# Turning and capping of counted blocks over two following blocks, and exponentials before the last capping

**Profiler page.** One profiled execution on the slowest core, in us unless ns is written; L12 is line 12 of the kernel. 1 busy time (PEld: TensorE's weight loads), 2 busy tenths in 40 slices (PEclk: granted clock), 3 DMA queues, 4 the chain that ended last, 5 costly groups with the idle time before them and its releaser, 6 DMA issues. The chain is left out here.

```text
span 5462.5 us, 75047 instructions
## 1 busy us (share of the span) xinstructions
PE 3594.6 (66%) x24417; PEld 2874.0 (53%) x24418; DVE 2740.9 (50%) x4426; ACT 1434.3 (26%) x2398; POOL 2711.9 (50%) x2029
## 2 busy tenths in 40 slices
PE   2399897898778978787878867200000014999998
PEld 1266675666556656565655655200000014999998
DVE  7366565565555645565555545574565316114303
ACT  0001233344445445455545545300000000000000
POOL 5788888788677877777777766000000150000000
PEclk9655555555555555555555555555555556999999
DMA  4234778898888888878787887423332222788886
GB/s 116 55 104 122 133 160 157 157 181 168 154 172 177 195 169 170 193 187 186 182 177 180 183 173 172 142 119 124 124 126 122 98 54 94 262 292 293 292 290 196
DMA packets 953422, 908.30 MB, mean 166 GB/s; under 512 B 739765, under 2 KB 826837, under 8 KB 948209
## 3 DMA queue, kind: packets, MB, share of 16 engines
q1 hardware_dynamic: 146059, 504.37, 28.6%
q10 hardware_dynamic: 671742, 288.90, 26.6%
q0 software_dynamic: 135472, 112.82, 10.7%
HBM read 558.46 MB, written 267.02 MB: 151 GB/s over the span
## 5 line engine op out<-in xcount | busy, mean ns | idle before, releaser
L441 POOL DMA_INDIRECT rows_mem<-node_projections,gidx x1600 | 2346.9, 1467 | 471.7 <-issue 432.3
L1240 PE MATMUL ps<-w_edge,feats 64*125 64x128 f32 x3200 | 1258.4, 495 | 123.5 <-DVE rows_mem L654 120.8
L1241 PE MATMUL ps<-wq,feats 128*125 128x64 f32 x3200 | 1088.4, 442 | 0.0
L1240 PEld LDWEIGHTS ps<-w_edge,feats 64*125 64x125 f32 x3200 | 784.6, 304 | 388.6 <-issue 160.8
L1241 PEld LDWEIGHTS ps<-wq,feats 128*125 128x125 f32 x3200 | 788.4, 308 | 362.2 <-issue 362.2
L1260 PE MATMUL ps<-count_mem 128*128 128x196 f16 x3136 | 605.5, 369 | 483.1 <-ACT ps L1032 465.3
L651 DVE TENSOR_TENSOR rows_mem<-ps,rows_mem 125x256 f32<-125x256 f32 x400 | 168.6, 422 | 1348.4 <-PE ps L1241 1094.0
L1027 ACT ACTIVATE count_mem<-ps,sixteen 128x392 f16<-128x392 f32 x784 | 451.8, 576 | 1324.6 <-PE ps L1260 966.9
L1260 PEld LDWEIGHTS ps<-count_mem 128*128 128x128 f16 x3136 | 457.7, 150 | 556.8 <-issue 525.7
L667 DVE TENSOR_TENSOR count_mem<-turned_lists,key_no 128x1568 f16<-128x1568 f16 x392 | 699.0, 1783 | 55.6 <-PE ps L1260 55.6
L1279 PE MATMUL ps<-ident,seg 125*65 125x125 f32 x1 | 0.5, 471 | 815.8 <-DVEq L759 815.8
(11 more groups left out here) (223 smaller groups left out, 2455.6 us busy)
## 6 DMA issues: line engine op xcount, KB each, us to landing
ring<-capped_counts SPq DMA_DIRECT2D x245, 784.0 KB, 4.5
feats<-in_edge_q SPq DMA_DIRECT2D x200, 500.0 KB, 5.1
counts_to_turn<-count_mem ACTq DMA_DIRECT2D x49, 1568.0 KB, 16.1
messages<-msg_mem SPq DMA_DIRECT2D x200, 253.9 KB
seg<-messages SPq DMA_DIRECT2D x20, 2539.1 KB
running_sums<-seg ACTq DMA_DIRECT2D x20, 2539.1 KB
feats<-in_edge_k SPq DMA_DIRECT2D x200, 250.0 KB, 4.8
capped_counts_turned<-count_mem ACTq DMA_DIRECT2D x49, 784.0 KB, 7.0
```

The costliest lines, as they stand in the source:

```text
L441: gp.indirect_dma_start(gat[:, u, j, :], None, table, bass.IndirectOffsetOnAxis(ap=gidx[:, u, j:j + 1], axis=0), bounds_check=last_node, o ...
L1240: pe.matmul(o[:, 0:2 * DIM], kf[h * DIM:(h + 1) * DIM, u, c * ROWS:(c + 1) * ROWS], w_edge[h * DIM:(h + 1) * DIM, :], start=True, stop=True)
L1241: m = pe.matmul(o[:, 2 * DIM:3 * DIM], qf[:, u, t * ROWS:(t + 1) * ROWS], wq[:, :], start=True, stop=True)
```

**Old kernel.**

| what | value |
| --- | --- |
| median of 3 runs | 5501.24 us (5470.59 to 5509.41) |
| profiled execution: own time, span | 5464.3 us, 5462.5 us |
| TensorE busy in the span | 3594.6 us, 66% |
| VectorE busy | 2740.9 us, 50% |
| ScalarE busy | 1434.3 us, 26% |
| GpSimd busy | 2711.9 us, 50% |

**Computes.**

```python
src_h = h[src]
se = jnp.concatenate([src_h, eh], axis=-1)
msg = leaky_relu(se @ W_msg, 0.01)
q = jnp.concatenate([qrh, qeh], axis=-1) @ W_q / 8
k = se @ W_k
att = jnp.sum(q * k, axis=-1)
e = jnp.exp(att - segment_max(att, dst)[dst])
agg = segment_sum((e / segment_sum(e, dst)[dst])[..., None] * msg, dst)
...
# layers 2 to 4: sums over the edges, scaled by degrees, for example
m = deg_inv_sqrt[row][:, None] * x[col]
x = segment_sum(m, row, num_segments=n) * deg_inv_sqrt[:, None]
```

**Change tried.** In the block loop, j counts the 16 pairs of the block being counted. Before, the block before it was capped as stored at j = 0 to 6, turned by the transposing load at j = 4, and its turned form capped at j = 9 to 15. After, the block before is turned at j = 8 and capped as stored at j = 9 to 15; the turned form of the block two before is capped at j = 0 to 6 and stored at j = 7. The DRAM buffer for turning is doubled. The exponentials stand between the block loop and what is left of the last two blocks, and the message loads wait for `built`, which is signalled after that rest.

```diff
-    turning = nc.dram_tensor("counts_to_turn", [PADDED, LANES], F16, kind="Internal").ap()
+    turning = nc.dram_tensor("counts_to_turn", [2, PADDED, LANES], F16, kind="Internal").ap()
...
-        CAP_AT, TURN_AT = 9, 4
+        TURN_AT = BLOCK_PAIRS - PIECES - 1
...
                 sp.wait_ge(msg_out[u], 16 * ITERS)
+            sp.wait_ge(built, 1)
             def load_messages(i, first):
...
-            sp.wait_ge(built, 1)
             for u in range(RING):
                 sp.wait_ge(seg_in[u], 16 * (RUNS // RING))
...
-                    if not first:
-                        after(j, b - 1, before, to, views, raw)
+                    if before > 1:
+                        cap_turned(j, b - 2, to, views, raw)
+                    if before:
+                        cap_caught(j, b - 1, 1 - s, to, views, raw)
...
-                sc.dma_start(turning.rearrange("(h l) c -> l h c", l=LANES), caught[:, s, :, :]).then_inc(to.caught_out, 16)
+                sc.dma_start(turning[s, :, :].rearrange("(h l) c -> l h c", l=LANES), caught[:, s, :, :]).then_inc(to.caught_out, 16)
+            def cap_caught(j, b, s, to, views, raw):
+                caught, turned, capped_t = views[0][:, s, :, :].rearrange("p h c -> p (h c)"), views[1], views[4]
+                if j == TURN_AT:
+                    sc.wait_ge(to.caught_out, (b + 1) * 16)
...
+                    sc.dma_start(turned, turning[s, :, :], transpose=True).then_inc(to.turned_in, 16)
...
+                cols = slice((j - TURN_AT - 1) * PIECE, (j - TURN_AT) * PIECE)
+                ins = sc.activation(capped_t[:, cols], caught[:, cols], ACT.Relu, bias=sixteen[:, 0:1], scale=-1.0, saturate=False)
+                if j == BLOCK_PAIRS - 1:
+                    ins.then_inc(to.t_ready, 1)
+                    sc.wait_ge(to.t_ready, b + 1)
+                    sc.dma_start(counts8_t[bass.ds(b, 1), :, :].rearrange("a p c -> (a p) c"), capped_t.bitcast(F16)).then_inc(to.t_out, 16)
+            def cap_turned(j, b, to, views, raw):
+                turned, capped_c = views[1], views[5]
+                if j == 0:
+                    sc.wait_ge(to.turned_in, (b + 1) * 16)
...
+                if j < PIECES:
+                    cols = slice(j * PIECE, (j + 1) * PIECE)
+                    ins = sc.activation(capped_c[:, cols], turned[:, cols], ACT.Relu, bias=sixteen[:, 0:1], scale=-1.0, saturate=False)
...
+                else:
+                    sc.wait_ge(to.c_ready, b + 1)
+                    sc.dma_start(counts8[:, bass.ds(b // GRP, 1), :, bass.ds(b % GRP, 1), :].rearrange("g a p k c -> (a p) g (k c)"),
+                                 capped_c.bitcast(F16).rearrange("p (g c) -> p g c", g=GRP)).then_inc(to.c_out, 16)
...
-                catch(0, 0, to, views, raw, first=True)
-                with sc.Fori(0, BLOCKS // 2) as i:
+                for b in range(3):
+                    catch(b, b % 2, to, views, raw, before=b)
+                with sc.Fori(0, (BLOCKS - 3) // 2) as i:
...
+            def catch_rest(to, views, raw):
                 for j in range(BLOCK_PAIRS):
-                    after(j, BLOCKS - 1, last, to, views, raw)
+                    cap_turned(j, BLOCKS - 2, to, views, raw)
+                    cap_caught(j, BLOCKS - 1, 0, to, views, raw)
+                for j in range(BLOCK_PAIRS):
+                    cap_turned(j, BLOCKS - 1, to, views, raw)
...
                 sc.nop().then_inc(built, 1)
...
             catch_all(count, first_views, False)
             sc.wait_ge(exp_in, 1)
             sc.activation(exp_w, seg_f, ACT.Exp).then_inc(exp_done, 2)
+            catch_rest(count, first_views, False)
```

More of the change, by code:

```diff
@@ L1012, in _, with catch @@
                 sc.activation(proj[:, 4 * q:4 * q + w, :], ps[:, q % 2, 0:w * 2 * DIM].rearrange("p (b f) -> p b f", f=2 * DIM), ACT.Copy).then_inc(proj_act, 1)
-            def catch(b, s, to, views, raw, first=False):
-                caught, turned, _, _, capped_t, capped_c = views
-                before = caught[:, 1 - s, :, :].rearrange("p h c -> p (h c)")
+            def catch(b, s, to, views, raw, before=2):
+                caught = views[0]
                 _, needs = nc.values_load_multi_w_load_instructions(
@@ L1035, in catch @@
                     sc.dma_start(counts[bass.ds(b, 1), :, 1, :].rearrange("a p c -> (a p) c"), caught[:, s, :, :].rearrange("p h c -> p (h c)")).then_inc(to.t_out, 16)
-                sc.dma_start(turning.rearrange("(h l) c -> l h c", l=LANES), caught[:, s, :, :]).then_inc(to.caught_out, 16)
-            def after(j, b, caught, to, views, raw):
-                _, turned, _, _, capped_t, capped_c = views
+                sc.dma_start(turning[s, :, :].rearrange("(h l) c -> l h c", l=LANES), caught[:, s, :, :]).then_inc(to.caught_out, 16)
+            def cap_caught(j, b, s, to, views, raw):
+                caught, turned, capped_t = views[0][:, s, :, :].rearrange("p h c -> p (h c)"), views[1], views[4]
                 if j == TURN_AT:
@@ L1051, in after @@
                     sc.wait_ge(to.t_out, (b + 1) * 16)
-                if raw:
+                if raw or j <= TURN_AT:
+                    return
+                if j == TURN_AT + 1:
+                    sc.wait_ge(to.t_out, (b + 1) * 16)
+                    sc.nop().then_inc(to.begun, 1)
+                cols = slice((j - TURN_AT - 1) * PIECE, (j - TURN_AT) * PIECE)
+                ins = sc.activation(capped_t[:, cols], caught[:, cols], ACT.Relu, bias=sixteen[:, 0:1], scale=-1.0, saturate=False)
@@ new lines, in cap_caught @@
+                if j == BLOCK_PAIRS - 1:
[6 more added lines that the diff above has]
+                    sc.wait_ge(to.turned_in, (b + 1) * 16)
+                    if raw:
+                        sc.dma_start(counts[bass.ds(b, 1), :, 0, :].rearrange("a p c -> (a p) c"), turned).then_inc(to.c_out, 16)
+                    else:
+                        sc.wait_ge(to.c_out, (b + 1) * 16)
+                        sc.nop().then_inc(to.begun, 1)
+                if raw or j > PIECES:
@@ L1053, in after @@
                     return
                 if j < PIECES:
-                    if j == 0:
-                        sc.wait_ge(to.t_out, (b + 1) * 16)
-                        sc.nop().then_inc(to.begun, 1)
                     cols = slice(j * PIECE, (j + 1) * PIECE)
-                    ins = sc.activation(capped_t[:, cols], caught[:, cols], ACT.Relu, bias=sixteen[:, 0:1], scale=-1.0, saturate=False)
+                    ins = sc.activation(capped_c[:, cols], turned[:, cols], ACT.Relu, bias=sixteen[:, 0:1], scale=-1.0, saturate=False)
@@ L1060, in after @@
                     if j == PIECES - 1:
[L1061 to L1072, removed]
@@ L1073, in after @@
                         ins.then_inc(to.c_ready, 1)
-                        sc.wait_ge(to.c_ready, b + 1)
-                        sc.dma_start(counts8[:, bass.ds(b // GRP, 1), :, bass.ds(b % GRP, 1), :].rearrange("g a p k c -> (a p) g (k c)"),
-                                     capped_c.bitcast(F16).rearrange("p (g c) -> p g c", g=GRP)).then_inc(to.c_out, 16)
+                else:
+                    sc.wait_ge(to.c_ready, b + 1)
+                    sc.dma_start(counts8[:, bass.ds(b // GRP, 1), :, bass.ds(b % GRP, 1), :].rearrange("g a p k c -> (a p) g (k c)"),
+                                 capped_c.bitcast(F16).rearrange("p (g c) -> p g c", g=GRP)).then_inc(to.c_out, 16)
@@ L1081, in catch_all @@
                     sc.nop().then_inc(to.t_out, 16)
-                catch(0, 0, to, views, raw, first=True)
-                with sc.Fori(0, BLOCKS // 2) as i:
+                for b in range(3):
+                    catch(b, b % 2, to, views, raw, before=b)
+                with sc.Fori(0, (BLOCKS - 3) // 2) as i:
                     for k in range(2):
-                        catch(2 * i + 1 + k, 1 - k, to, views, raw)
-                last = views[0][:, 0, :, :].rearrange("p h c -> p (h c)")
+                        catch(2 * i + 3 + k, 1 - k, to, views, raw)
+            def catch_rest(to, views, raw):
                 for j in range(BLOCK_PAIRS):
-                    after(j, BLOCKS - 1, last, to, views, raw)
+                    cap_turned(j, BLOCKS - 2, to, views, raw)
+                    cap_caught(j, BLOCKS - 1, 0, to, views, raw)
+                for j in range(BLOCK_PAIRS):
+                    cap_turned(j, BLOCKS - 1, to, views, raw)
                 sc.wait_ge(to.c_out, 16 * (BLOCKS + 1))
@@ L1177, in _ @@
                 catch_all(recount, again_views, True)
+                catch_rest(recount, again_views, True)
                 first_hop(1)
```

**Effect.** Change in run time: +3.5%.

The change makes the kernel slower: 5675.61 us (median of 4 runs, 5666.17 to 5704.19) against 5485.91 us before (the three runs given above and the profiled one), a ratio of 1.0354 (95% interval 1.0289 to 1.0418). The profiled execution after has a span of 5681.1 us, 218.6 us more than before.

A forecast was written before the change was run, and what follows sets the result against it. The prediction took GpSimd's 254.7 us wait for VectorE as the edge phase's limit on gains, with TensorE waiting for ScalarE behind it. It summed 5501 - 100 + 30 to about 5430 us, range 5365 to 5505 us.

The forecast's parts named there:

- What bounds the phase: Edge phase: GpSimd's 254.7 us wait for VectorE caps the gain; TensorE's 465.3 us wait for ScalarE reaches it only indirectly.
- Spreading the two stops: Block loop: nine pairs instead of four between ScalarE's stops gain 2 to 2.5 us in some 45 blocks, about 100 us.
- The number of activations, stores and transposes stays.: Block loop: the change leaves these counts as they were; no time was added for them.
- The end of the phase: After the block loop: exponentials first, remaining cappings, transpose and store after; first message load about 30 us later, unhidden.
- 4 us earlier: After the block loop: the exponentials themselves start about 4 us earlier than before.
- The other side: Late blocks bound by ScalarE's total work, early by gathers: 15 us recovered, tail costs 35, 5520 us; no separate chance given.

**Why the prediction was wrong.**

**Main cause.** The change issues the store of the capped turned counts (784 KB, in pieces of 896 bytes) about 0.6 us ahead of the transposing load, on the same queue. That load (the turning load) reads the stored counts back turned, once for each block of 128 nodes. It then keeps ScalarE from its next instruction for 19.2 us on average instead of 12.4 us, and TensorE waits for ScalarE. With that store moved behind the load, and nothing else changed, the kernel took 5371.3 us instead of 5675.6 us; with only that store moved ahead of the load in the kernel before, it took 5782.4 us instead of 5486 us.

**What bounds the phase.** It was said that TensorE waits for ScalarE to clear a bank, and that this reaches the time only through GpSimd's waits for VectorE. The sizes agree. Against the kernel before, GpSimd's wait rose from 254.7 to 439.1 us in the changed kernel while the edge phase grew by 192.4 us; it fell to 145.3 us, and the phase by 99 us, with the store moved behind the load; it rose to 580.6 us, and the phase by 330 us, with the store put ahead of the load in the old order.

**Spreading the two stops.** It was said that nine window pairs in place of four between ScalarE's two stops of a block, the one behind the store to the DRAM buffer and the one at the turning load, would give about 100 us back. With the change made but the capped store behind the load, the phase ended at 3360.4 us where the kernel before had 3459.6 us, 99 us earlier. By the medians it is more: 115 us of the whole time, with about 23 us lost at the end. So the term was about right in size; in the changed kernel it was overrun. Its reason, that two stops close together add up, is not shown by itself: in the same comparison ScalarE's stops at the load shrank by 609.8 - 556.6 = 53 us in total, and the 50.0 us of waits for turned counts went.

**The step that failed: "The number of activations, stores and transposes stays."** So the forecast said, and its sum then put the change in length of the stop at the turning load at nothing, without a reason; it had read one such stop, of 10.23 us. The number did stay; the length didn't: it went from 12.4 to 19.2 us on average. In the new order of the work the store just ahead makes it 19.2 us instead of 11.6 us, and that costs 304 us of the time. The diff showed the store and the load next to each other, at window pairs 7 and 8 of a block, and the timeline before showed no other DMA of ScalarE issued within the 11.5 us ahead of any turning load. The sum should have asked what the load's 6 to 35 us depended on, as they varied sixfold in the kernel before. The excess is not hidden by ScalarE's idle time either: between the kernel with the store behind the load and the changed kernel, ScalarE's stops differ by 922.6 - 556.6 = 366 us and the phase by 292 us.

**The end of the phase.** About 30 us were forecast for doing the exponentials first and the last capping behind them. From VectorE's last instruction before the exponentials to the first message load it took 36.9 us instead of 10.5 us, 26.4 us more. With the exponentials put back behind the capping it took 15.1 us. This term was right within 4 us. The exponentials were forecast to come 4 us earlier; counted from the start of VectorE's last instruction they came 7.0 us earlier (2.0 us behind it instead of 9.0 us), as the 4.06 us that the forecast read was only the last of what held them up.

**The other side.** The forecast named 5520 us for the case that moving the stop recovers little. The measured time, 5675.6 us, went past that too, since this case also kept the stop at its length.

**What the queue's window means.** The Trainium skill, in "Perfetto Trace Analysis", section "What 'DMA-bound' means", says of an issuing engine's slices that the profiled window is descriptor generation, not data movement. The traces agree that the window is not the data's time: in the kernel with the store moved behind, the load held the queue for a median of 7.3 us and landed after 15.0 us. But its length depends on what was issued just before, with a median of 19.3 us in the changed kernel, where the store stands ahead, and so is no fixed cost of the instruction. In "DMA: Bandwidth & Descriptors", section "Issuing engines are not separate DMA queues", it says that time on the sequencer to initiate a DMA is usually small relative to the DMA itself; here the store in 256-byte rows stopped ScalarE for 8.5 us and landed after 16.1 us, and the load stopped it for 12.4 us, so this case is outside that "usually".

**What else makes the load long.** A store on ScalarE's own queue is not the only thing that goes with a long stop. In the kernel with the store moved behind, the 19 turning loads before which SyncE had issued a load of edge features within 3 us lasted 20.3 us on average, the other 30 6.9 us, and no load of one group reached the other (12.5 us and more, 9.3 us and less). With the store ahead, in the changed kernel, the two groups (again 19 and 30) lasted 25.2 and 16.1 us. In the kernel before they were 11 loads with 20.8 us and 38 with 9.8 us, among these some of up to 21.1 us, and with the store put ahead there 25.8 and 18.9 us. So the store ahead goes with some 5 us more in one group and 9 us more in the other, in both orders of the work. The part of SyncE's loads is read from the traces; no run moved them.

**What stays open.** How a transfer that was just issued makes the load hold the queue longer is not shown. Whether the same store would do it from another engine's queue was not tried, nor whether its 896-byte pieces or its bytes matter. The stop was short again (8.06 us) 0.66 us behind the store, once the gathers and the loads of edge features had ended, which suggests that the other traffic has a part in it; which of it was not separated.

**What to carry to other kernels.**

When a DMA issue holds up a compute engine, don't take its duration for a constant: when work is moved to balance an engine, list what each DMA will follow in its queue and what the other queues issue then, and look at the spread of its durations before you take one for the sum. If a transposing load and a store must be near each other on one queue, try the store behind the load; here that was worth 304 us. An idle total labelled as issue, divided by its count and set beside the same count after, finds such a shift at once.

**What the runs showed of the hardware.**

The issue of a transposing load of 6272 x 128 two-byte elements lasted 5.8 to 35 us in the kernel with the store moved behind it, and 8.1 to 38.5 us in the changed kernel, with the store ahead. In the former kernel it lasted at most 9.3 us, unless SyncE had issued a load of edge features in the 3 us before, and then at least 12.5 us; this was observed, not tested by a change. Waiting for the store to land before issuing the load made wait and load together 2.4 us shorter per block than issuing at once, and the kernel 104 us faster. ScalarE is busy for only a quarter of the span, and still 366 us more of its stops (922.6 us against 556.6 us, store ahead against store behind) made the edge phase 292 us longer (3652.0 us against 3360.4 us): four fifths of what stopped a little-used engine came through.
